# Adding a mask term of the attention scores on DVE for one group and on Pool for the other, with the turns of two lanes made anew

**Profiler page.** One profiled execution on the slowest core, in us unless ns is written; L12 is line 12 of the kernel. 1 busy time (PEld: TensorE's weight loads), 2 busy tenths in 40 slices (PEclk: granted clock), 3 DMA queues, 4 the chain that ended last, 5 costly groups with the idle time before them and its releaser, 6 DMA issues.

```text
span 190.6 us, 4083 instructions; the slowest of 8 cores (186.1 to 190.6 us)
## 1 busy us (share of the span) xinstructions
PE 180.4 (95%) x1573; PEld 142.8 (75%) x1573; DVE 115.3 (61%) x292; ACT 94.0 (49%) x274; POOL 54.4 (29%) x86
## 2 busy tenths in 40 slices
PE   7999999999999999999998999899977999999883
PEld 2765878899878798887886888658854679987652
DVE  6487997114363653949778667797559941002883
ACT  1336776332453444222326544694458953924780
POOL 5208501051021369646012115621176013000000
PEclk9988888888888858888888888888886788889999
DMA  6999999992000000000000000000000000000001
GB/s 173 252 326 309 327 340 341 370 328 88 0 3 0 0 0 5 0 0 0 3 0 2 0 3 0 5 0 0 3 0 3 0 0 3 0 0 0 5 0 58
DMA packets 3037, 14.06 MB, mean 74 GB/s; under 512 B 487, under 2 KB 1097, under 8 KB 2250
## 3 DMA queue, kind: packets, MB, share of 16 engines
q1 hardware_dynamic: 2576, 12.94, 20.7%
q10 hardware_dynamic: 442, 0.86, 1.6%
HBM read 13.53 MB, written 0.26 MB: 72 GB/s over the span
## 4 chain that ended last, share of the span: by engine, by line
PE 88%; ACT 5%; DVE 3%; issue 1%; POOL 1%; POOLq 0%; DVEq 0%
PE l_banks L594 9%; PE l_banks L423 9%; PE l_banks L605 9%; PE l_banks L394 6%; PE l_banks L411 6%; PE l_banks L518 5%; PE l_banks L755 4%; PE l_banks L538 4%; PE l_banks L439 4%; PE l_banks L716 3%; PE l_banks L579 2%; PE l_banks L566 2%; PE l_banks L502 2%; PE l_banks L673 2%; PE l_banks L581 2%; ACT l_work L1384 2%
## 5 line engine op out<-in xcount | busy, mean ns | idle before, releaser
L394 PE MATMUL l_banks<-ones_bf 128*128 128x512 bf16 x43 | 15.8, 475 | 1.4 <-POOLq L1701 1.4
L1592 POOL TENSOR_TENSOR l_small<-l_small,scalars 128x1 f32<-128x1 f32 x12 | 6.6, 554 | 36.6 <-DVE l_small L883 36.6
L518 PE MATMUL l_banks<-w_first,l_work 128*128 128x128 f32 x80 | 13.4, 305 | 1.7 <-ACT l_work L1384 1.2
L518 PEld LDWEIGHTS l_banks<-w_first,l_work 128*128 128x128 f32 x80 | 10.2, 152 | 5.0 <-ACT l_work L1384 1.9
L1346 ACT COPY l_work<-l_banks 128x512 f32<-128x512 f32 x18 | 10.4, 600 | 6.2 <-PE l_banks L720 3.3
L938 DVE TENSOR_REDUCE l_small<-l_work 128x8 f32<-128x512 f32 (+1 forms) x20 | 13.0, 675 | 0.0
L423 PE MATMUL l_banks<-l_work,w_b 128*128 128x128 f32 x64 | 11.6, 344 | 0.0
L1415 ACT ACTIVATE l_work<-l_banks,vecs 128x128 f32<-128x128 f32 x32 | 9.4, 370 | 4.3 <-PE l_banks L594 4.2
L423 PEld LDWEIGHTS l_banks<-l_work,w_b 128*128 128x128 f32 x64 | 10.4, 247 | 1.0 <-issue 0.6
L1658 POOL TENSOR_TENSOR l_work<-l_work,l_xaS 128x256 f32<-128x256 f32 x8 | 5.3, 677 | 16.1 <-DVE l_work L1123 15.8
L394 PEld LDWEIGHTS l_banks<-ones_bf 128*128 128x128 bf16 x43 | 4.8, 116 | 6.7 <-issue 3.3
(11 more groups left out here) (262 smaller groups left out, 420.8 us busy)
## 6 DMA issues: line engine op xcount, KB each, us to landing
w_d<-in_w_d SPq DMA_DIRECT2D x1, 3072.0 KB, 36.3
w_m<-in_w_m SPq DMA_DIRECT2D x2, 1024.0 KB, 12.8
w_c<-in_w_c SPq DMA_DIRECT2D x1, 1792.0 KB, 27.8
w_b<-in_w_b SPq DMA_DIRECT2D x1, 1632.0 KB, 17.9
w_kv<-in_w_kv SPq DMA_DIRECT2D x1, 1408.0 KB, 22.9
consts<-in_consts SPq DMA_DIRECT2D x1, 554.0 KB, 19.3
l_inT<-in_inT SPq DMA_DIRECT2D x2, 256.0 KB, 4.7
l_own_in<-in_own SPq DMA_DIRECT2D x2, 256.0 KB, 8.3
```

What stands on the lines that cost most here:

```text
L394: pe.matmul(L.bk.all[:, i * BANK:(i + 1) * BANK].rearrange("p (n k) -> p n k", k=P), ones_bf[:, :], ones_bf[:, :].unsqueeze(1).to_broadcas ...
L518: ins = pe.transpose(t[:, i * P:(i + 1) * P], L.probs[u][:, i * P:(i + 1) * P], ident)
```

**Starting point.**

| | before |
|---|---|
| time, median of 2 runs | 192.18 us (192.01 to 192.35) |
| time of the profiled execution | 192.37 us |
| its span, slowest core (core 6) | 190.6 us (all cores 186.1 to 190.6) |
| mean granted clock of core 6 | 0.827 |
| PE busy | 180.4 us, 95% |
| PE weight loads busy | 142.8 us, 75% |
| DVE busy | 115.3 us, 61%, 292 instructions |
| ACT busy | 94.0 us, 49% |
| Pool busy | 54.4 us, 29%, 86 instructions |
| chain that ended last | PE 88%, ACT 5%, DVE 3%, issue 1%, Pool 1% |

**Computes.**

```python
def attention(q, k, v, mask):
    scores = jnp.einsum('bhqd,bhkd->bhqk', q, k) / jnp.sqrt(jnp.float32(HD))
    scores = scores * mask - 10000.0 * (1.0 - mask)
    probs = jax.nn.softmax(scores, axis=-1)
    return jnp.einsum('bhqk,bhkd->bhqd', probs, v)
...
ln_out = layernorm(hidden_states, ln1_s, ln1_b)
qkv = ln_out @ w_qkv + b_qkv
q, k, v = jnp.split(qkv, 3, axis=-1)
ctx = merge_heads(attention(split_heads(q), split_heads(k), split_heads(v), ltor_mask))
x = hidden_states + ctx @ w_ao + b_ao
ln_out = layernorm(x, ln2_s, ln2_b)
q = ln_out @ w_q + b_q
k, v = jnp.split(encoder_states @ w_kv + b_kv, 2, axis=-1)
ctx = merge_heads(attention(split_heads(q), split_heads(k), split_heads(v), cross_mask))
x = x + ctx @ w_co + b_co
```

**Modification.** DVE adds the second mask term of the first group itself, ahead of its maximum and behind both mask products; Pool still adds that of the second group. DVE waits for the term of the mask, which Pool makes once, and for its own mask product; the signal "added" counts one addition per attention. The strings ORDER and the table BUSY are made anew: the order of steps of all four engines differs in many places of the whole kernel, also far from the two attentions, and there are 40 filler products instead of 43, at other places.

```diff
@@ -86,7 +86,7 @@
 
 SIGNALS = [
     ("in_loaded", 1, 16), ("mask0_loaded", 1, 16), ("x_loaded", 1, 16), ("rest_loaded", 1, 16), ("mask3_loaded", 1, 16), ("stored", 1, 16),
-    ("masks", 2, 1), ("pads", 1, 1), ("va_pads", 1, 1), ("cross_c", 1, 1), ("max", 7, 1), ("added", 4, 1), ("shifted", 2, 1), ("probs", 5, 1),
+    ("masks", 2, 1), ("pads", 1, 1), ("va_pads", 1, 1), ("cross_c", 1, 1), ("max", 7, 1), ("added", 2, 1), ("shifted", 2, 1), ("probs", 5, 1),
     ("inv", 4, 1), ("scaled", 4, 1), ("variance", 6, 1), ("rstd", 7, 1), ("normed", 6, 1), ("normed3", 1, 1), ("bias", 5, 1),
     ("square", 1, 1), ("col", 2, 1), ("sx", 1, 1), ("xxx", 1, 1), ("mixed", 4, 1), ("mixed_w", 1, 1), ("w_done", 1, 1), ("rk", 1, 1), ("kv3", 1, 1),
     ("scanned", 1, 1), ("read", 4, 1), ("bt", 1, 1), ("rstd_own", 1, 1), ("yT", 1, 1), ("kk", 2, 1),
@@ -96,30 +96,30 @@
 
 ORDER = {
     "PE": (
-        "0111111001100000010000000100110111101001000000101101011110001101001001111010101000111000101110100110"
-        "0101011101100110001111010010110110000001011101101001011100000010111110010000100111011001101101011001"
-        "10000111101"
+        "0101111011100000010100100100001101110100000001001110101111100010100111000011101000101100101110100110"
+        "0101101110110001001111010010101100100000110011110010111010000011011110010000010000101011101111001100"
+        "10001111111"
     ),
     "DVE": (
-        "0110100111100000101000000111011100111000000011111110000011001110010101010101010110100010101001101101"
-        "0011000101010010100101101010110100111001010101010110101"
+        "0100101111100010100000100011101101011000010101101110000011001110010101101001010110100010101000110110"
+        "0101001010100100101001011110110100111000001011010111101"
     ),
     "ACT": (
-        "1001100000011001011000011010101100101001101010011010101101110100110010001110111010011100100100110101"
-        "0010111100001011010100110100010111001110010110101"
+        "1001100010101000101100100011110100011001100001011100101111010001100101010101111001011010001001101100"
+        "0101111010000111010110001000100101111000110011111"
     ),
-    "POOL": "0101101001000011001010000111111001101100011010001110110",
+    "POOL": "100011000110100101100000011111100110011010010110110",
     "SP": "01",
 }
 
 
 BUSY = (
     {
-        "start": 13, "l0 probsT 1": 2, "l0 rows": 2, "spread": 1, "fv": 1, "self probsT 1": 2, "self heads": 3, "self rows": 1,
-        "cross inv": 2, "l3 probsT 1": 7,
+        "start": 11, "l0 inv": 1, "l0 normT": 1, "decay1": 2, "cross probsT 0": 3, "cross probsT 1": 2, "cross inv": 1,
     },
     {
-        "l0 v": 1, "l0 rows": 1, "ln1 normT": 1, "ln2 normT": 1, "self normT": 2, "self probsT 0": 1, "self inv": 1, "cross q": 1,
+        "l0 probsT 0": 2, "proj maa_v": 1, "var_y": 1, "wo": 1, "fv": 2, "self normT": 2, "self k": 1, "self scores": 2,
+        "self probsT 1": 1, "cross probsT 0": 3, "l3 heads": 2,
     },
 )
 
@@ -991,8 +991,15 @@
 
                 if tag == "l3":
                     src = scores(u).rearrange("p j (n k) -> p j n k", k=S)
+                elif u == 0:
+                    c_ready, c = (self_c_ready, self_c[:, :]) if tag == "self" else (sig["cross_c"], L.cross_c)
+                    v.wait_ge(c_ready.sem, c_ready.at())
+                    v.wait_ge(L.bk.taken_sem((tag, "scores", 0)), L.bk.taken_at((tag, "scores", 0)))
+                    src = blocks2(0)
+                    v.tensor_tensor(src, src, c.unsqueeze(1).unsqueeze(1).to_broadcast([P, 2, MB, S]), ALU.add).then_inc(L.own_v.sem, L.own_v.up())
+                    v.wait_ge(L.own_v.sem, L.own_v.n)
                 else:
-                    v.wait_ge(sig["added"].sem, sig["added"].at(2 * (ATT[tag] - 1) + u + 1))
+                    v.wait_ge(sig["added"].sem, sig["added"].at(ATT[tag]))
                     src = blocks2(u)
                 nmax = L.nmax[:, n * u:n * u + n].rearrange("p (j n) -> p j n", j=2)
                 ins = v.tensor_reduce(nmax, src, AX_X, ALU.max, negate=True)
@@ -1606,11 +1613,10 @@
             if tag == "self":
                 p.wait_ge(self_c_ready.sem, self_c_ready.at())
             c = (self_c[:, :] if tag == "self" else L.cross_c).unsqueeze(1).to_broadcast([P, 2 * MB, S])
-            for u in range(2):
-                p.wait_ge(L.bk.taken_sem((tag, "scores", 2 * u)), L.bk.taken_at((tag, "scores", 2 * u)))
-                q = L.probs[u].rearrange("p (n k) -> p n k", k=S)
-                p.tensor_tensor(q, q, c, ALU.add).then_inc(L.sig["added"].sem, 1)
-                yield
+            p.wait_ge(L.bk.taken_sem((tag, "scores", 2)), L.bk.taken_at((tag, "scores", 2)))
+            q = L.probs[1].rearrange("p (n k) -> p n k", k=S)
+            p.tensor_tensor(q, q, c, ALU.add).then_inc(L.sig["added"].sem, 1)
+            yield
 
         def p_lane(p, L):
             sig, bk = L.sig, L.bk
@@ -1629,7 +1635,7 @@
             p.wait_ge(sig["mask3_loaded"].sem, sig["mask3_loaded"].at())
             p.tensor_scalar(L.mask3, L.mask3_raw, 0, MASKED, ALU.is_equal, ALU.mult).then_inc(sig["masks"].sem, 1)
             p.wait_ge(sig["rest_loaded"].sem, sig["rest_loaded"].at())
-            p.tensor_scalar(L.cross_c, L.cross_m, 10000.0, -10000.0, ALU.mult, ALU.add)
+            p.tensor_scalar(L.cross_c, L.cross_m, 10000.0, -10000.0, ALU.mult, ALU.add).then_inc(sig["cross_c"].sem, 1)
             for n, out in enumerate((L.xaS, L.xcS)):
                 p.tensor_copy(out[:, :, :, 0], L.cols[:, 1 - n]).then_inc(sig["col"].sem, 1)
             yield
```

**Outcome.** Run time went up by 1.3%.

The kernel with the change takes 195.26 us (median of 11 runs, 194.17 to 197.28) against 192.95 us of the kernel before (10 runs, 192.01 to 195.45): a ratio of 1.0132, 95% interval 1.0097 to 1.0167. It is slower, by 1.3%.

What follows compares the result with a forecast made beforehand. The prediction took PE to bound the kernel, busy for 180.4 of 190.6 us. From 192.2 it took 0.7 us for turns and fillers and nothing sure for the change itself, giving 191.5 us, range 188.8 to 194.3.

Steps and rivals of the forecast that it cites:

- DVE's addition priced at 0.69 us: Self and cross attention, between scores and exponentials: four Pool additions of 1.28 us each become four of 0.69 us on DVE.
- Pool can start on the second group as soon as the second mask product ends: Cross attention of one lane: Pool starts at 141.04, the second group's maximum near 142.4 instead of 142.73.
- within 0.2 us per attention and lane: Both attentions: first exponentials start about 0.2 us later or 0.2 us earlier; under 0.8 us in all.
- only the attention's own lane was followed: One lane's cross attention: addition and maximum after the second mask product end near 142.4, against 142.20 before.
- DVE is far from full: DVE over the kernel: the four additions give it about 2.8 us more, and it still has room.
- The second group's earlier start: Both attentions: second group's shift ends some 0.3 us earlier, but ACT is busy until 144.26, so the gain is hidden.
- three fewer in all: Filler products on PE, 43 to 40 at 475 ns each: 1.4 us less work, about half in time PE would idle.
- forecast for the whole: Whole kernel: 0.7 us less from the new turns and fillers, nothing sure from the moved addition itself.
- The rival that the prediction named: New turns on PE: it idles some 4 us more, with a lower clock, ending at 196.5 us; slower by over 2%: 0.08.

**Why the prediction was wrong.**

It gave 191.5 us with a range of 188.8 to 194.3; measured were 195.26, a ratio of 1.0132 (1.0097 to 1.0167) to the kernel before.

**Main cause: the addition on DVE.** With all new turns and fillers kept and Pool adding both groups the kernel took 193.32 us beside 192.8 of before, 0.3% more. With DVE adding the first group it took 195.26 beside 192.95, and 194.87 beside 192.22 on another chip, 1.2 to 1.4% more by the quotients of the medians. So of the 2.3 to 2.7 us about 0.5 belong to the turns and fillers, and about 2 to the addition. The mean spans of the cores with a granted clock near 0.83 say 0.6 us and 1.5 us. In the stretch from the recurrent block to the third layer's MLP, which holds both attentions, the same step shows: 44.7 us before, 45.5 to 46.8 with the new turns, 47.9 to 48.7 with DVE's addition as well. It isn't bound to the new turns: with all turns as before and the addition alone moved, on a chip with a higher clock, the ratio was 1.0238 (1.0169 to 1.0307).

**The step that failed: DVE's addition priced at 0.69 us.** The prediction took that from an instruction of the same size that ran while Pool was idle, DVE's subtraction of the maximum. A core works on its batch entries in two halves, lanes 0 and 1. In the cross attention of lane 0 the addition took 1.75 to 1.76 us on all sixteen cores of two traces, since Pool's addition of the second group had begun 0.16 us before it. Where DVE began first, its addition took 0.68 and Pool's 1.58 to 1.66 instead of 1.27. One of the two holds the other up; this is called the collision below. The prediction said that Pool can start on the second group as soon as the second mask product ends, and counted that as a gain; DVE's own addition follows that same product, so this is what makes the two collide. Before, Pool's addition ran beside DVE's mask product, which reads PSUM, and that took its 0.68 us all the same.

The Trainium skill, page "SBUF — State Buffer", section "SBUF: two separate sides", says that DVE and GpSimd share one pair of SBUF ports as an exclusive lock, and that a DVE operation with two SBUF inputs, against one of GpSimd that reads SBUF, competes for it: whichever starts first holds it for its whole length. The traces agree in who waits, with 1.75 us for DVE's addition behind Pool's and 1.65 for Pool's behind DVE's, but the wait isn't quite that long: DVE's addition ended 0.55 us after Pool's and not its own 0.68.

The trace of the kernel before had a sign of it. In the self attention of one lane DVE's subtraction of the maximum (L1004), which has two operands in SBUF, ran beside Pool's second addition, and that took 1.72 to 1.73 us on all its cores, where the others took 1.26 to 1.29. So Pool's two additions took 2.96 us there, and 2.49 in the cross attention:

```profile
122.26 2.96 POOL L1612 TENSOR_TENSOR l_work<-l_work,self_c 128x512 f32<-128x512 f32 x2 [1.79 <-DVE l_work L988]
123.34 0.74 DVE L1004 TENSOR_TENSOR l_work<-l_work,l_small 128x512 f32<-128x512 f32 x1
140.20 2.49 POOL L1612 TENSOR_TENSOR l_work<-l_work,l_cross_c 128x512 f32<-128x512 f32 x2 [1.36 <-DVE l_work L988]
```

**The bound of "within 0.2 us per attention and lane" failed in one of four places.** From the first product of the scores to the first exponential it is 4.52 and 5.5 us in the two lanes' self attentions, and 3.9 us in lane 1's cross attention (up to 4.5 on cores whose clock is at 0.50 in that time), whether DVE or Pool adds in the new turns. In lane 0's cross attention it is 5.0 us with DVE adding and 3.95 with Pool adding and the same turns (3.75 before). That is the collision's 1.05 us, and it is the one place where the move of the addition delays the exponentials.

**The second step that failed: only the attention's own lane was followed.** In the new turns lane 1's transposed input stands on DVE right behind lane 0's addition and maximum, and PE needs it for lane 1's queries. PE began these 5.5 to 5.6 us after lane 0's scores, against 2.1 before; with Pool adding and the same turns it was 4.4, and with DVE adding both groups, so no collision, 4.5. So 2.3 us of this delay come from the turns and 1.1 from the collision. The turns' part is largely paid for: lane 0's scores come 1.5 us sooner.

**What the wait sets off.** PE idled 2.4 to 2.5 us, and in each of the eight cores of both traces of the changed kernel the granted clock then stood at 0.50, the 1.2 GHz level, for 3.4 or 6.8 us. With Pool adding, the idle time ahead of the queries was 0.71 us, after 0.79 us shortly before, and four of eight cores kept their clock. On those four the stretch was 1.2 us shorter (45.6 against 46.8). Between cores that had 0.50 for the same 3.4 us, the stretch is 1.2 us longer with the addition on DVE (47.9 against 46.7), about the length of the collision. The mean difference is 2.0 us (48.1 against 46.1), so the other 0.8 belong to the clock, which fell on every core instead of half of them. That the longer gap is what makes the clock fall each time was seen side by side and wasn't tried by itself: with gaps of 2.4 to 2.5 us it fell on 16 of 16 cores (on 8 of 8 more in the changed kernel without the fillers of the cross attention), with 1.35 to 1.41 us on 6 of 8, and in the kernel before, whose gaps there are under 1 us, on 8 of 16. Nor does each fall cost as much. In the kernel before the stretch was 44.6 us without it and 44.6 to 44.8 with it, since the fall began after lane 1's scores, in time that PE partly waits anyway; in the changed kernel it began before them.

**Does taking the collision away bring it back?** Not by giving DVE both additions: 194.68 us beside 192.22, 0.2 us better than the change. The delay of the queries shrank by its 1.1 us, but the addition of the second group held up the second exponentials of the self attention, and lane 0's cross scores came 1.5 us later. "DVE is far from full" (62% of the span) was true of the span and not of these stretches, another point that the prediction passed over.

**What held.** The second group's earlier start gained nothing: in the cross attention its exponentials began 2.2 us (lane 0) and 1.9 us (lane 1) after the first group's, which last 2.0 us, and just so with Pool adding both groups in the same turns. The fillers are minor: without those of the cross attention the stretch changed by half a microsecond at most. The prediction counted three fewer in all, and it was four, which is 0.5 us more of PE's work by its own price of 475 ns. Ahead of the stretch the new turns save about 0.7 us, as much as was forecast for the whole. Behind it, from the MLP to the end, the changed kernel took 33.8 to 34.2 us and the kernel before 34.2 to 34.8, on the cores near 0.83. But that isn't shown to be the turns' doing: on these cores the clock rose from 0.81 to 1.00 at 172 to 174 us in both kernels, and the changed one, about 3 us behind by then, spent that much less of its end at 0.81 (an estimate: 0.19 of 3 us, 0.6 us). On the cores whose clock didn't rise there it took 36.0 us, and before 35.7. In the stretch itself the new turns lose 0.8 to 2.1 us even with Pool adding, so the sum of turns and fillers was +0.5 us and not -0.7.

The rival that the prediction named, one lane's wait put ahead of the other lane's ready work with a lower clock behind the gap, is what happened on DVE, together with a longer wait that it didn't name, and for 2.3 to 2.7 us in all and not 4. The listing of the new turns already showed whose step comes after the addition.

**Open.** At the higher clock the new turns with Pool adding were 1.4% slower than before (1.0107 to 1.0177), at the lower one 0.3%. Single cores with a clock of 0.97 to 1.00 in the runs on the other chips show a loss of that kind too: mean spans of 171.6 us before, 173.0 with the new turns and Pool adding, and 174.6 with DVE's addition as well. So there the turns cost 1.4 us and the addition 1.6. The kernel before was not traced at the higher clock, so where the turns' loss lies isn't known. Putting the old turns of the cross attention back while DVE adds did not help there (ratio 1.0242), so the losses of turns and addition don't simply add up.

**What to carry to other kernels.**

Price an elementwise instruction that moves from Pool to DVE with what Pool is doing at that moment: if DVE's has two operands in SBUF and Pool's reads SBUF too, and the same event releases both, they run nearly one after the other. Here the pair took 1.8 to 1.9 us, where each alone takes 0.68 and 1.27. Where engines keep a fixed order of two lanes, follow also the other lane's step that comes next on the engine that gets the work; here that step fed PE, which bounds the kernel. An engine that is busy for 62% of the span can still be the one that everything waits for in one stretch.

**What the runs showed of the hardware that was not expected.**

A two-operand DVE addition in SBUF took 680 to 690 ns alone, and 1121, 1391 and 1758 ns where it began 0.7, 0.4 and 0.1 to 0.2 us behind one of Pool's: in each case it ended 0.55 us after Pool's had ended. Where DVE's began first, Pool's took 1.58 to 1.66 us instead of 1.27. It hits an instruction with one tensor operand as well: with Pool adding and the new turns, lane 1's norm, a DVE tensor_scalar of 128 x 256 from SBUF to SBUF, took 0.98 us beside Pool's addition on all eight cores, instead of 0.40. DVE's maximum of 128 x 512 from SBUF kept its 0.67 to 0.69 us beside Pool's additions, as did the products that read PSUM.

Cores of one execution can have mean granted clocks as far apart as 0.83 and 0.99, with spans of 192 and 174 us for the same program. In the profiled execution of the kernel after, cores of the same die differ so: cores 4 and 5 have 0.85, cores 6 and 7 0.99. The slowest cores set the time, so a stretch is only to be compared between cores of a like clock.
